# Tokeniser and norms in two 64-row halves, folded weights, one semaphore a load, landmarks summed directly

### Which function is being tuned?

```python
# tokeniser: x (8,3,64,64) -> 64 patches of 192 features per batch
tokens = layernorm(patches, ln1_g, ln1_b) @ W1 + b1
tokens = layernorm(tokens, ln2_g, ln2_b)
tokens = concatenate([tokens, tokens, tokens], axis=1)
h1 = silu(layernorm(tokens @ Wp1 + bp1, lnp_g, lnp_b))
h = concatenate([h1 @ Wp2 + bp2, txt], axis=1)      # 192 + 77 tokens of 64
# layer 0 attention on the normed stream: Nystrom with 128 landmarks of 3 tokens
xn = layernorm(_layernorm(h)) * ln_g + ln_b; zeros padded ahead
qkv = xn @ w_qkv
q_l, k_l = means over groups of 3 tokens
att = softmax(q k_l) @ pinv(softmax(q_l k_l), 6 iterations) @ (softmax(q_l k) @ v)
h = _layernorm(h) + h + (att + conv(v)) @ w_out + b_out
# then, not touched by the change:
h = h + mixture of 8 experts(_layernorm(h))
h = h + 8-head distance attention(_layernorm(h))
h = h + shared and 4-expert MLP(_layernorm(h))
```

### What does the change do?

The stream and its norms lie in two halves of 64 partitions, four batches in each, where they were 64 partitions with eight batches; the projection weights of the attention are stored twice, padded with zeros, so that each batch takes its half. The centring of the token norms and their scales are multiplied into W1 and Wp1 by small operations, and the first norm's reciprocal root is applied after the product. The two norms of the stream take their roots on 16 columns per half of the tokens and are spread by small products. The landmarks are summed from the unrepeated tokens, already scaled by a third. Each load, or group of small ones, has a semaphore. Products of a zero tile ("spin") fill TensorE's pauses, and activation tables are loaded by a dummy operation ahead of use. GpSimd adds the residual at the start of the second block. In the pseudoinverse the state ST has two buffers, the first product of the next batch goes to other banks ahead of the transposes of turn1, and some inserted work is at other steps. The diff, cut to its core:

```diff
+                sp.dma_start(CO[:, C_AVP:C_AVP + 128], const[:, C_AVP:C_AVP + 128]).then_inc(sem("patches"), 16)
                 sp.dma_start(XA0[:, :], xpatch[0:128, :]).then_inc(sem("patches"), 16)
                 sp.dma_start(XA1[:, :], xpatch[128:PF, :]).then_inc(sem("patches"), 16)
-                sp.dma_start(CO[:, 0:C_SEL], const[:, 0:C_SEL]).then_inc(sem("patches"), 16)
-                sp.dma_start(G1A[:, :], ln1[0:128, :]).then_inc(s_load, 16)
-                sp.dma_start(G1B[:, :], ln1[128:PF, :]).then_inc(s_load, 16)
-                sp.dma_start(W1A[:, :], w1[0:128, :]).then_inc(s_load, 16)
-                sp.dma_start(W1B[:, :], w1[128:PF, :]).then_inc(s_load, 16)
-                sp.dma_start(VE[:, :], vec).then_inc(s_load, 16)
-                sp.dma_start(CO[:, C_SEL:C_W], const[:, C_SEL:C_W]).then_inc(s_load, 16)
-                sp.dma_start(HU[0:D, :, NI:NI + NX], txt.rearrange("f (b n) -> f b n", b=B)).then_inc(s_load, 16)
-
+                sp.dma_start(CO[:, 0:C_AVP], const[:, 0:C_AVP]).then_inc(sem("consts"), 16)
+                sp.dma_start(CO[:, C_AVP + 128:C_SEL], const[:, C_AVP + 128:C_SEL]).then_inc(sem("consts"), 16)
+                sp.dma_start(MA[:, 0:W_QKV], mat[:, 0:W_QKV]).then_inc(sem("token_mats"), 16)
+                sp.dma_start(HU[:, :, NI:NI + NX], txt.rearrange("f (b n) -> f b n", b=BP)).then_inc(sem("text"), 16)
+                sp.dma_start(MB[:, :], mat[:, W_Q:W_W]).then_inc(sem("more_mats"), 16)
+                sp.dma_start(MA[:, W_QKV:W_Q], mat[:, W_QKV:W_Q]).then_inc(sem("mats"), 16)
+                sp.dma_start(WI[:, :], wide).then_inc(sem("wides"), 16)
+                sp.dma_start(CO[:, C_SEL:C_W], const[:, C_SEL:C_W]).then_inc(sem("selects"), 16)
+                sp.dma_start(TP[:, :, :], taps.rearrange("u (h n) -> u h n", h=H)).then_inc(sem("toeplitz"), 16)
+
+                sp.wait_ge(sem("mats"), 16)
+                sp.wait_ge(sem("wides"), 16)
...
+                act.dma_start(W1A[:, :], w1[0:128, :]).then_inc(sem("w1_in"), 16)
+                act.dma_start(W1B[:, :], w1[128:PF, :]).then_inc(sem("w1_in"), 16)
+                act.dma_start(G1A[:, :], ln1[0:128, :]).then_inc(sem("w1_in"), 16)
+                act.dma_start(G1B[:, :], ln1[128:PF, :]).then_inc(sem("w1_in"), 16)
+                act.dma_start(VE[:, :], vec).then_inc(sem("w1_in"), 16)
...
+                def centred(k, dst, src, rows):
+
+                    act.wait_ge(sem("w_sum"), k + 1)
+                    nc.scalar.mul(MN[0:rows, k:k + 1], MN[0:rows, k:k + 1], 1.0 / D).then_inc(sem("w_mean"), 1)
+                    act.wait_ge(sem("w_mean"), k + 1)
+                    nc.scalar.activation(dst[:, :], src, ACT.Identity, bias=MN[0:rows, k:k + 1]).then_inc(sem("w_cent"), 1)
+                    act.wait_ge(sem("w_cent"), k + 1)
...
+                nc.scalar.mul(WGA[:, :], WCA[:, :], G1A[:, 0:1]).then_inc(sem("w_prep"), 1)
...
+                act.wait_ge(sem("consts"), 32)
+                warm(ACT.Sqrt)
...
-                nc.scalar.activation(XS[:, :], PS[:, 1, :], ACT.Sqrt, bias=col(CO, C_EPS)).then_inc(sem("p_std"), 1)
-                short_ln_act(act, "t2", 2, TS // 2, [False])
-                short_ln_act(act, "tp", 2, TS // 2, [False])
-                act.wait_ge(sem("tp_aff"), 1)
-                nc.scalar.activation(TN[:, :], XA1[:, :], ACT.Silu).then_inc(sem("silu"), 1)
-
-                short_ln_act(act, "a", 4, 2 * U, [False, True])
+                nc.scalar.activation(TR[:, :], PS[:, 1, 0:HC], ACT.Sqrt, bias=col(CO, C_EPS)).then_inc(sem("p_std"), 1)
+                act.wait_ge(sem("b1_mm"), 1)
+                nc.scalar.copy(CB[:, 0:1], PS[:, 3, 0:1]).then_inc(sem("b1"), 1)
+                act.wait_ge(sem("b1"), 1)
+                act.wait_ge(sem("t2_cent"), 1)
+                nc.scalar.activation(TQ[:, :], TC[:, :], ACT.Square, bias=CB[:, 0:1]).then_inc(sem("t2_sq"), 1)
+                nc.scalar.activation(TB[:, :], TC[:, :], ACT.Identity, bias=CB[:, 0:1]).then_inc(sem("t2_b"), 1)
...
+                warm(ACT.Silu, 1)
+                act.wait_ge(sem("tp_done"), 1)
+                nc.scalar.activation(TC[:, :], TN[:, :], ACT.Silu, scale=VE[:, V_GP:V_GP + 1], bias=VE[:, V_BP:V_BP + 1]
+                                     ).then_inc(sem("silu"), 1)
+                warm(ACT.Sqrt, 2)
...
+                act.wait_ge(sem("a_var"), 2)
+                for n, t in ((1, True), (0, False)):
+                    nc.scalar.activation(AI[:, n, :], PS[0:UT, 4, 0:16], ACT.Sqrt, scale=1.0 + EPS if t else 1.0,
+                                         bias=col(CO, C_EPS2 if t else C_EPS, UT)).then_inc(sem("a_std"), 1)
+                for n in (1, 0):
+                    act.wait_ge(sem("a_inv"), 1)
+                    nc.scalar.copy(AW[:, n, :, :], AI[:, n, :].unsqueeze(2).broadcast_to([UT, 16, D])
+                                   ).then_inc(sem("a_wide"), 1)
+                    if n:
+                        act.wait_ge(sem("third"), 1)
+                        act.wait_ge(sem("zeroed"), 3)
+                        for c in range(2):
+                            act.wait_ge(sem("a_norm"), c + 1)
+                            nc.scalar.activation(pairwise(X3, c), A2[:, c, :], ACT.Identity, scale=V3[:, 0:1],
+                                                 bias=V3[:, 1:2]).then_inc(sem("a_third"), 1)
...
+                def spin(n):
+
+                    for _ in range(n):
+                        nc.tensor.matmul(PS[:, SPIN, :], ZK[:, 0:128], ZK[:, :], start=True, stop=True)
...
+                spin(8)
...
+                spin(6)
+                pe.wait_ge(sem("w_prep"), 2)
+                pe.wait_ge(sem("p_cent"), 2)
+                for o, half in enumerate(HALVES):
+                    nc.tensor.matmul(PS[half, 2, 0:HC], WGA[:, :], XC0[:, sides[o]], start=True, stop=False)
+                for o, half in enumerate(HALVES):
+                    last = nc.tensor.matmul(PS[half, 2, 0:HC], WGB[:, :], XC1[:, sides[o]], start=False, stop=True)
+                last.then_inc(sem("tok1"), 1)
...
+                for c, g, cols, k in parts:
+                    if g == 0:
+                        pe.wait_ge(sem("a_sq"), c + 1)
+                    last = nc.tensor.matmul(PS[0:UT, 4, k:k + 2], AQ[:, c, cols], CO[:, C_AVG:C_AVG + 2 * D:D],
+                                            start=True, stop=True)
+                    if g == 3:
+                        last.then_inc(sem("a_var"), 1)
+                spin(2)
+
+                def spread(n, bank):
+
+                    for c, g, cols, k in parts:
+                        last = nc.tensor.matmul(PS[:, bank + c, cols], AW[:, n, k:k + 2, :].rearrange("p a d -> p (a d)"),
+                                                ident[0:UT, 0:UT], start=True, stop=True)
+                        if g == 3:
+                            last.then_inc(sem("a_spread"), 1)
+
+                pe.wait_ge(sem("a_wide"), 1)
+                spread(1, 5)
+                pe.wait_ge(sem("a_kept"), 2)
+                pe.wait_ge(sem("a_wide"), 2)
+                spread(0, 1)
...
-                v.reciprocal(XQ0[:, :], XS[:, :]).then_inc(sem("p_rstd"), 1)
+                v.reciprocal(TR[:, :], TR[:, :]).then_inc(sem("p_rstd"), 1)
                 dve.wait_ge(sem("p_rstd"), 1)
-                v.tensor_tensor(XA0[:, :], XC0[:, :], XQ0[:, :], ALU.mult).then_inc(sem("p_norm"), 1)
-                v.tensor_tensor(XA1[:, :], XC1[:, :], XQ0[0:D, :], ALU.mult).then_inc(sem("p_norm"), 1)
-                dve.wait_ge(sem("p_norm"), 2)
-                dve.wait_ge(s_load, 16 * 7)
-                v.tensor_scalar(XC0[:, :], XA0[:, :], G1A[:, 0:1], G1A[:, 1:2], ALU.mult, ALU.add).then_inc(sem("p_aff"), 1)
-                v.tensor_scalar(XC1[:, :], XA1[:, :], G1B[:, 0:1], G1B[:, 1:2], ALU.mult, ALU.add).then_inc(sem("p_aff"), 1)
...
-                v.tensor_scalar(TK[0:D, :], PS[0:D, 2, :], VE[0:D, V_B1:V_B1 + 1], None, ALU.add).then_inc(sem("tok1_b"), 1)
-                short_ln_dve(dve, "t2", 2, TS // 2, [lambda c: TN[:, c * TS // 2:(c + 1) * TS // 2]])
-                dve.wait_ge(sem("t2_done"), 2)
-                v.tensor_scalar(TN[:, :], TN[:, :], VE[0:D, V_G2:V_G2 + 1], VE[0:D, V_B2:V_B2 + 1], ALU.mult, ALU.add
-                                ).then_inc(sem("t2_aff"), 1)
-                dve.wait_ge(sem("tok2"), 1)
-                v.tensor_scalar(TK[0:D, :], PS[0:D, 3, :], VE[0:D, V_BP1:V_BP1 + 1], None, ALU.add).then_inc(sem("tok2_b"), 1)
-                short_ln_dve(dve, "tp", 2, TS // 2, [lambda c: TN[:, c * TS // 2:(c + 1) * TS // 2]])
-                dve.wait_ge(sem("tp_done"), 2)
-                v.tensor_scalar(XA1[:, :], TN[:, :], VE[0:D, V_GP:V_GP + 1], VE[0:D, V_BP:V_BP + 1], ALU.mult, ALU.add
-                                ).then_inc(sem("tp_aff"), 1)
+                v.tensor_tensor(TC[:, :], PS[:, 2, 0:HC], TR[:, :], ALU.mult).then_inc(sem("t2_cent"), 1)
+                dve.wait_ge(sem("t2_std"), 1)
```

(104 more changed lines are left out.)

296 lines of the change are left out of this document (164 added, 132 removed).

### What did one profiled run look like?

How to read it: one execution, slowest core, us unless ns; L and a number is a source line. 1 busy time by engine, 2 the same in 40 slices (tenths; PEclk the granted TensorE clock), 3 DMA queues, 4 the chain that set the end, 5 groups by cost and what they waited for, 6 DMA issues and landing times. The chain is left out here.

```text
span 780.4 us, 14575 instructions
## 1 busy us (share of the span) xinstructions
PE 683.7 (88%) x5878; PEld 516.9 (66%) x5878; DVE 456.7 (59%) x869; ACT 336.1 (43%) x753; POOL 237.6 (30%) x212
## 2 busy tenths in 40 slices
PE   4464986989999999999997999986999999998896
PEld 1034876888888898988886655555666666667465
DVE  1446375768686859577653533343677777763522
ACT  2031453443543443544423655533555555543631
POOL 6502242344434445343453022202222222201001
PEclk9999986999999999999998799995999999996999
DMA  8000000000000000000000000000000000000000
GB/s 302 36 1 0 2 1 1 1 3 2 1 2 2 2 1 2 2 1 2 2 1 2 1 1 1 1 1 0 1 1 2 2 1 1 1 1 1 0 12 18
DMA packets 4553, 8.05 MB, mean 10 GB/s; under 512 B 3528, under 2 KB 3528, under 8 KB 4232
## 3 DMA queue, kind: packets, MB, share of 16 engines
q10 hardware_dynamic: 576, 5.08, 1.6%
q1 hardware_dynamic: 3912, 2.06, 1.1%
HBM read 6.58 MB, written 0.55 MB: 9 GB/s over the span
## 5 line engine op out<-in xcount | busy, mean ns | idle before, releaser
L826 POOL TENSOR_TENSOR STD<-STD,NN 91x492 f32<-91x492 f32 (+1 forms) x96 | 103.8, 1098 | 161.2 <-DVE NN L961 137.7
L580 PE MATMUL PS<-NN 128*91 128x123 f32 (+1 forms) x768 | 88.8, 267 | 9.9 <-DVE NN L961 9.5
L580 PE MATMUL PS<-ST 128*91 128x123 f32 x768 | 93.7, 274 | 4.1 <-ACT ST L744 2.4
L580 PEld LDWEIGHTS PS<-NN 128*91 128x91 f32 x768 | 80.6, 159 | 19.2 <-DVE NN L961 16.0
L961 DVE SCALAR_TENSOR_TENSOR NN<-ST,PS 91x492 f32<-91x492 f32 x96 | 61.7, 660 | 53.6 <-PE PS L580 53.3
L580 PEld LDWEIGHTS PS<-ST 128*91 128x91 f32 x768 | 84.7, 161 | 10.8 <-ACT ST L744 4.0
L752 ACT ACTIVATE STD<-ST 91x492 f32<-91x492 f32 (+1 forms) x96 | 51.4, 562 | 49.7 <-DVE ST L967 49.5
L1584 PE MATMUL PS<-QR,KA 128*128 128x270 f32 x256 | 71.5, 409 | 0.0
L1698 DVE TENSOR_SCALAR CL<-PS,K 128x270 f32<-128x270 f32 x144 | 65.7, 496 | 9.1 <-PE PS L1584 3.7
L967 DVE SCALAR_TENSOR_TENSOR ST<-PS,STD 91x492 f32<-91x492 f32 (+1 forms) x96 | 55.9, 599 | 15.4 <-POOL STD L826 7.9
L1639 ACT ACTIVATE EX<-CL,NG 128x540 f32<-128x540 f32 x64 | 46.7, 741 | 32.8 <-DVE CL L1698 32.7
(11 more groups left out here) (293 smaller groups left out, 1245.5 us busy)
## 6 DMA issues: line engine op xcount, KB each, us to landing
MB<-mat ACTq DMA_DIRECT2D x1, 2048.0 KB, 12.6
TP<-taps ACTq DMA_DIRECT2D x1, 1204.0 KB
WI<-wide ACTq DMA_DIRECT2D x1, 902.0 KB, 5.8
MA<-mat ACTq DMA_DIRECT2D x1, 806.0 KB, 7.8
CO<-const SPq DMA_DIRECT2D x1, 512.0 KB, 3.8
out<-OS SPq DMA_DIRECT2D x8, 45.0 KB
CO<-const SPq DMA_DIRECT2D x1, 356.0 KB, 3.8
XA<-xpatch SPq DMA_DIRECT2D x1, 256.0 KB, 3.0
```

The costliest lines, as they stand in the source:

```text
L580: last = nc.tensor.matmul(PS[0:NL, PINV + q, h % 4 * SW + c0:(h % 4 + 1) * SW], x[:, h, 0:NL], x[:, h, c0:SW], start=True, stop=True)
L826: nc.gpsimd.tensor_tensor(TD[:, 4 * q:4 * q + 4, c0:SW], SA[:, 4 * q:4 * q + 4, c0:SW], NN[0:NL, 4 * q:4 * q + 4, c0:SW], ALU.subtract).th ...
```

### How fast was the old version?

| | us |
|---|---|
| median of 3 runs | 782.38 |
| lowest and highest | 776.78, 784.58 |
| the profiled execution's own time | 782.25 |
| its span | 780.4 |
| mean granted TensorE clock | 0.953 |
| PE, DVE, ACT, POOL busy in the span | 683.7, 456.7, 336.1, 237.6 |
| PE, DVE, ACT, POOL busy in the first 75 us | 35.5, 34.5, 15.1, 27.9 |

### What happened to the run time?

Faster: a run takes 3.2% less time than it did.

The changed kernel took 755.37 us, median of 4 runs (754.92 to 756.43), against 779.62 us of the kernel before, also 4 runs: a ratio of 0.9684, 95% interval 0.9623 to 0.9745. The profiled execution took 756.43 us, with a span of 754.4 us.

What follows compares the result with a forecast made beforehand. The prediction took the first block to be bound by a chain of waits ahead of a barrier. Gains of 27 us there, 1 in the second block's start and 2 between batches summed to 30, giving 752 us, range 740 to 765.

Steps and rivals of the forecast that it cites:

- The chain: First block: a chain of waits ahead of a barrier; shortened, it ends at 44 to 46 us instead of 72.0.
- The reciprocals: First block, VectorE: the first reciprocal, half as wide, falls from 3.35 to about 1.75 us.
- the stream's part: First block: from the three token norms' end at 29 us to the stream's norm at 36.
- VectorE works almost always behind the operation that has just ended elsewhere: First block, 9.8 to 72.0 us: VectorE mostly waits on other engines; no engine is busy half its time.
- that is 27 us: First block: the new chain ends at 44 to 46 us, the old block at 72.0, a gain of 27 us.
- should run the chain's products at the later rate: First block: zero products keep TensorE busy, so products run at 1.05 columns per ns instead of 0.49.
- the first step no longer waits for the PT copies, 1.27 us: Second block: the first step stops waiting for two PT copies, 1.27 us, entered in the sum as 1 us.
- 0.3 us for each of seven: Between batches: the next start product moved ahead of the transposes gives perhaps 0.3 us each, 2 us in all.
- The strongest way to the other side: TensorE's granted clock stays low some 60 us more, giving 30 us back, ending at 785 us; slower had chance 0.02.

### Why the prediction held in its time and where its steps missed

The forecast was 752 us, faster; measured were 755.37 us, a ratio of 0.9684 (0.9623 to 0.9745). The main cause is the one that it named, the shorter serial chain of the first block, which ended at 50.84 us instead of 71.98: 21.1 of the 26.0 us by which the profiled span shrank. But the time came out near the forecast in part by luck: the first block was sized 5.9 us too large, the start of the second 8.2 us too small, and another 6.3 us were missed where there was no term or one of the wrong sign (0.4 at the barrier, 3.7 in the batches, 2.2 in the later blocks).

The chain: right in kind, and larger than forecast. In the tokeniser each operation waits for another engine, so narrower and fewer operations come off the time. The stream was ready 22.4 us earlier (27.05 in place of 49.47 us), and VectorE's work of the block was over at 42.31 us, where 44 to 46 had been forecast. That the work, and not the clock, gives most of it is shown by the changed kernel without its zero products: its first block still ended 17.1 us earlier than before (54.90 us), and the kernel took 761.05 us. Zero products alone, added to the old kernel, ended the block only 2.4 us earlier, with the time the same (ratio 0.9966, 0.992 to 1.0012); this second side is weaker, as there they twice held up the chain's own products, by 1.3 and 1.7 us. One piece was put back by itself, the 512-column norm and scales ahead of the first product: the chain was 6.8 us longer by it, of which, with other operations faster, the block ended 4.0 us later, and the kernel took 760.98 us, 5.6 more. The reciprocals took 1.75 us, as forecast.

Within the chain the sizes missed both ways. Forecast were the patches centred at 11 us, the first product scaled at 18, the token norms ended at 29 and the stream's norm at 36; measured were 8.42, 13.78, 24.72 and 36.42. So the stream's part, put at 7 us, took 11.7; in it a group of 16 small products that spread the roots took 3.69 us, nearly all of it at the lower clock.

The reading that VectorE works almost always behind the operation that has just ended elsewhere: wrong for the last quarter of the old block. From 53.98 to 71.98 us VectorE had no idle time, 18.0 us of its own work. From the stream's readiness to the end of VectorE's long work it was 22.2 us before and 15.3 after, so this part gave 7.0 of the 29.4 us, by less work and not by fewer waits; a faster TensorE could give nothing there.

What no run separates: the loads were issued in another order with their own semaphores, and tables were loaded ahead of use, and both are in the 17.1 us. The traces bound them. Without zero products the patches were centred 0.8 us earlier than before; a wait of 0.80 us for a load ahead of the old scales is gone; and one table load of 1.28 us stood on the old chain, ahead of the stream's roots. Together, as an estimate, that is under 3 of the 17.1 us.

The step "that is 27 us": wrong, it was 21.1. It took the end of VectorE's chain for the end of the block. Behind the chain TensorE still had 16 weight products for WVO and 16 one-column products for FB1, which before ended at 64.04 us under VectorE's work and now ended at 50.64, bare, the last group alone 6.98 us. With them moved ahead, into a pause of the tokeniser, VectorE's wait of 8.36 us was gone; yet only 2.5 us came of it at the block's end and 0.8 in the kernel's time (754.54 us), as they took 8.9 us in a pause that had no room for them. Two profiles with the same code of the first block differ by 1.5 us at its end, so 2.5 is not much.

The step that TensorE "should run the chain's products at the later rate": half right. It did until about 24 us. Then, after a stretch in which TensorE was busy 1.48 of 3 us, the granted clock fell, came back for a while (0.85 from 30 to 33 us), and was 0.50 from 33 us, so that the last third of the block, tail included, ran at the lower level. The zero products gave the block 4.1 us, 1.8 of them at the patches' mean. The Trainium skill, in "TensorE: Matmul & The Clock Gate", section "What's actually happening", says that the gate follows how busy the engine has been and knows two levels. The fall agrees; 20 us of the old landmark stage, in which a busy TensorE stayed at the lower rate, do not (see the last section).

The step "the first step no longer waits for the PT copies, 1.27 us": mis-sized, and on the wrong side of the first iteration. The landmark stage that opens the second block, from its first landmark copy to the first ST (the first state of the pseudoinverse), gained 9.2 us (51.8 us where it had been 61.1). 3.6 of them belong to the new order of the second block, as they vanish with the old one. Most of that, 2.6 us, is the stretch from the start product to the first ST, 3.77 us before and 1.18 after: the step counted the copies, and not the transposes ahead of them. But then the first iteration waits (its second product at 113.98 us, for operands ready at 109.24). The rest, 5.6 us, was in no term. It goes with the projections' 128 rows: the old kernel with these products over 128 rows instead of 96 had a stage of 54.6 us. Whether that reaches the kernel's time is open: that kernel's ratio was 0.9975 (0.994 to 1.0011), its stage's 6 us partly given back in later blocks that took 367.0 to 371.4 us in the profiles of all eight kernels, with the same code there.

The step "0.3 us for each of seven" between batches, 2 us: wrong. Seven periods took 251.3 us before, 252.4 after, 251.1 with the old order put back. TensorE was busy through the boundary, as the prediction itself said, and moving its work did not shorten it. With the old order in place of the new the kernel took 755.15 us, the same.

The strongest way to the other side, a low clock that lasts 60 us longer, did not come. The clock was low from 33 to about 63 us and again in parts of the next 40, as it had been before. By its own terms it would have ended at 782 us (752 and 30), not at 785.

Sum of the profile: 21.1 of the first block, less 0.4 up to the first landmark copy, 9.2 in the stage, less 1.7 to the last product of the iterations, less 2.2 in the untouched blocks: 26.0 us. By the medians the gain is about 24 us.

### What carries over to other kernels?

A block that ends in a barrier ends with its last engine: when one engine's chain is cut by half, look through the programs of the others for work that was hidden behind it, and look for a pause that is long enough for it; the one tried here was not. Where every operation waits for another engine, fold scales and centring into weights and norms behind the product first; one norm put back cost 4.0 us at the end of the block here. Zero products to hold TensorE's clock were worth a few microseconds on a chain already short. On the long one they gave nothing measurable, but some of them stood ahead of products that the chain waited for. Moving work across a boundary where the engine is already busy gave nothing.

### What did the runs show of the hardware?

A busy TensorE did not always get the higher clock. In the kernel before, with 96-row projections, it was busy 4.00 of 4 us in each window from 80 to 100 us of the landmark stage, and a group of 16 products of 96 columns still took 0.97 us at 96.57 us and 0.59 only at 104.48. With nothing changed but the rows of the projections, 128 in place of 96 and half of them zero, the same group took 0.59 us at 82.72, and the granted clock was 1.00 from 81 us. I had not expected the rows of a product to bear on it. There is one profile of each kernel, but all eight agree: the second time that this group ran it took 0.97 us in the two kernels with 96 rows and 0.59 in the six with 128. Why, no run shows.

A granted clock of 1.00 ahead of the first change that a trace records says little. In the kernel before it read 1.00 through the first 100 us, but two records of 512 columns took 2.07 us; with zero products ahead, in the changed kernel, they took 1.12 us, also under 1.00. The durations decide.

The multiplication TN that ends a token norm (256 columns, both inputs in SBUF) took 0.42 to 0.49 us in the changed kernel without zero products and in the one with the first norm put back; in the changed kernel one of the two took 2.23, 1.8 us more on the chain. There GpSimd's subtraction WL was under way at the same time. The row of GpSimd's timeline in the changed kernel:

```profile
22.09 2.35 POOL L344 TENSOR_TENSOR WL<-MB,WH 128x1024 fp32r<-128x1024 f32 x1
```

VectorE's operation began at 22.49 us and ended at 24.72, 0.28 after WL. In the kernels with the old order in the second block, with the first norm put back and with the weight products moved ahead, the TN that began during WL also ended 0.28 to 0.29 us after it. Where TN began first, at 21.66 us in the kernel without zero products and 0.04 ahead of WL, it took 0.42 us, and WL 2.59 in place of 2.35. The Trainium skill, in "SBUF — State Buffer", section "SBUF: two separate sides", says that VectorE and GpSimd share a pair of ports under an exclusive lock, which the operation that starts first holds to its end, among them one of VectorE with two SBUF inputs against one of GpSimd that reads SBUF; the trace agrees.
